# Mean squares of the attention output taken from its transpose

## The diff under test

ScalarE copies the attention output unscaled to zp ("act yT"). TensorE transposes zp into the other half of the PSUM bank, so that tokens are on the partitions and each head's 32 columns lie side by side. ScalarE squares this, scaled so that squares come out divided by 32, into a new buffer sqe whose rows of 33 hold the constant EPS in the last place. VectorE sums each row of 33 into ms. The group-norm weight is now applied by VectorE in the product with the spread gr. All numbers of AT differ, and they are now separate for each of the four streams, where the two sequences had shared theirs; FIRST_AT gets an entry "act yT" at the former place of "act sq", which moves 1.5 later; LATER_GATHERS, which places the table gathers of the later pairs, differs too. The tables in the diff are cut to a few lines.

```diff
-LATER_GATHERS = (7.05, 12.5, 21.34, 22.17, 59.24, 65.47, 86.1, 94.55, 101.98, 104.91, 113.22, 119.36)
+LATER_GATHERS = (13.37, -37.78, 25.64, -16.69, 62.91, 70.54, 74.44, 85.07, 101.13, 106.65, 114.36, 119.54)
...
-    "act sq": ((19.47, 14.9, 15.77), (16.27, 16, 14.51), (19.47, 14.9, 15.77), (16.27, 16, 14.51)),
...
-    "dve ms": ((19.57, 20.38, 20.88), (22.65, 22.83, 20.03), (19.57, 20.38, 20.88), (22.65, 22.83, 20.03)),
...
-    "pe ms": ((18.56, 17.8, 19.86), (20.07, 18.87, 19.61), (18.56, 17.8, 19.86), (20.07, 18.87, 19.61)),
...
+    "act yT": ((17.57, 14.37, 15.63), (16.86, 15.17, 14.38),
+        (20.95, 15.42, 13.27), (14.42, 14.19, 15.54)),
+    "act sq": ((-12.62, -33.1, 20.19), (20.61, 19.35, 15.7),
+        (-39.42, -101.31, 14.01), (14.93, 0.78, 17.16)),
...
+    "dve ms": ((17.84, 19.1, 22.06), (22.82, 19.39, 21.09),
+        (17.81, 19.11, 18.31), (22.4, 23.94, 20.36)),
...
+    "pe ms": ((17.92, 19.18, 17.89), (20.72, 17.29, 18.04),
+        (21.36, 16.96, 17.69), (22.45, 17.13, 19.31)),
...
-        sq = two(sb, "sq", [P, CH, H])
+        sqe = two(sb, "sqe", [P, CH * HEADS, HD + 1])
...
                 yield at("act sq", it, s, h, l)
-                act.wait_ge(y_p[s], nth(k, 2, h))
-                act.activation(sq[s][:, CS[h], :], chunks(bank_a(s, h))[:, 0:2, :], ACT.Square)
-                act.activation(zp[s][:, TS[h]], bank_a(s, h)[:, 0:2 * P], ACT.Copy, scale=param("gn_w", l))\
-                   .then_inc(y_sq[s], 1)
+                act.wait_ge(yt_p[s], nth(k, 2, h))
+                act.activation(sqe[s][:, h * n:(h + 1) * n, 0:HD],
+                               bank_a(s, h)[:, 2 * P:].rearrange("p (n d) -> p n d", d=HD), ACT.Square,
+                               scale=float(HD) ** -0.5).then_inc(y_sq[s], 1)
...
+                yield at("act yT", it, s, h, l)
+                act.wait_ge(y_p[s], nth(k, 2, h))
+                act.activation(zp[s][:, TS[h]], bank_a(s, h)[:, 0:2 * P], ACT.Copy).then_inc(yT_s[s], 1)
...
+                dve.memset(sqe[s][:, :, HD:], EPS)
...
                 yield at("dve ms", it, s, h, l)
-                dve.wait_ge(ms_p[s], nth(k, 2, h))
-                dve.tensor_scalar(ms[s][:, h * n:(h + 1) * n], a[:, 2 * P:2 * P + n], 1.0 / HD, EPS, ALU.mult, ALU.add)\
+                dve.wait_ge(y_sq[s], nth(k, 2, h))
+                dve.tensor_reduce(ms[s][:, h * n:(h + 1) * n], sqe[s][:, h * n:(h + 1) * n, :], axis=AX_X, op=ALU.add)\
                    .then_inc(y_ms[s], 1)
                 yield at("dve z", it, s, h, l)
                 dve.wait_ge(rT_y[s], nth(k, 2, h))
-                link(dve.tensor_tensor(zp[s][:, ts], a[:, 2 * P:], zp[s][:, ts], ALU.mult))
+                link(dve.scalar_tensor_tensor(zp[s][:, ts], a[:, 2 * P:], param("gn_w", l), zp[s][:, ts], ALU.mult, ALU.mult))
...
                 yield at("pe ms", it, s, h, l)
-                pe.wait_ge(y_sq[s], nth(k, 2, h))
+                pe.wait_ge(yT_s[s], nth(k, 2, h))
                 for c in half_chunks(h):
-                    last = mm(a[:, 2 * P + c % 2 * HEADS:2 * P + (c % 2 + 1) * HEADS], sq[s][:, c, :],
-                              const("heads").rearrange("p (n d) -> p n d", d=HD)[:, :, 0])
-                last.then_inc(ms_p[s], 1)
+                    last = pe.transpose(a[:, 2 * P + c % 2 * P:2 * P + (c % 2 + 1) * P], zp[s][:, chunk(c)], eye)
+                last.then_inc(yt_p[s], 1)
```

More of the change, by code:

```diff
@@ L42 @@
 }
-FIRST_GATHERS = ((-15, -13.75, -12.5, -11.25, -10, -8.75, -7.5, -6.25, -5, -3.75, -2.5, -1.25), (-15, -13.75, -12.5, -11.25, -10, -8.75, -7.5, -6.25, -5, -3.75, -2.5, -1.25), (-15, -13.75, -12.5, -11.25, -10, -8.75, -7.5, -6.25, -5, -3.75, -2.5, -1.25), (-15, -13.75, -12.5, -11.25, -10, -8.75, -7.5, -6.25, -5, -3.75, -2.5, -1.25))
-NEXT_GATHERS = ((30, 32.6, 35.2, 37.8, 40.4, 43, 45.6, 48.2, 50.8, 53.4, 56, 58.6), (30, 32.6, 35.2, 37.8, 40.4, 43, 45.6, 48.2, 50.8, 53.4, 56, 58.6), (30, 32.6, 35.2, 37.8, 40.4, 43, 45.6, 48.2, 50.8, 53.4, 56, 58.6), (30, 32.6, 35.2, 37.8, 40.4, 43, 45.6, 48.2, 50.8, 53.4, 56, 58.6))
+FIRST_GATHERS = (
[4 rows of a table added]
+NEXT_GATHERS = (
[4 rows of a table added]
 LAGS = ((0.09, 11.97), (28.45, 40.29))
@@ L48 @@
 AT = {
[4 rows of a table removed]
-    "act qkT": ((-12.08, 10.24, 7.54), (8.14, 11.51, 6.74), (-12.08, 10.24, 7.54), (8.14, 11.51, 6.74)),
[8 rows of a table removed]
-    "dve rope": ((6.97, 8.28, 5.56), (6.37, 7.95, 8.85), (6.97, 8.28, 5.56), (6.37, 7.95, 8.85)),
[6 rows of a table removed]
-    "act spread": ((21.25, 23.28, 21.07), (24.25, 21.09, 20.25), (21.25, 23.28, 21.07), (24.25, 21.09, 20.25)),
-    "pe rT_y": ((24.08, 23.76, 23.24), (23.19, 24.23, 21.95), (24.08, 23.76, 23.24), (23.19, 24.23, 21.95)),
-    "pool gr": ((24.97, 21.59, 25.23), (24.31, 22.36, 19.74), (24.97, 21.59, 25.23), (24.31, 22.36, 19.74)),
@@ L72 @@
-    "pool rstd0": ((54.68,), (57.78,), (54.68,), (57.78,)),
-    "pool rstd": ((64.81,), (70.48,), (64.81,), (70.48,)),
-    "pool rstd_r": ((8.44,), (7.86,), (8.44,), (7.86,)),
[14 rows of a table removed]
[L89 to L107, removed]
+    "pool rstd1": ((-145.21, 3.75, 8.39), (32.6, 1.26, 0.29),
+        (-145.21, 2.07, -0.76), (32.6, 4.2, -1.61)),
+    "pool rstd2": ((2.78, 6.97, 3.95), (4.18, 3.09, 4.04),
+        (2.14, -0.06, 3.03), (0.85, 1.17, 1.73)),
+    "act norm1_T": ((0.92, -75, 0.8), (-0.3, -2.09, 1.12),
+        (0.69, 2.5, -0.44), (0.95, 0.92, 1.86)),
@@ new lines @@
+    "act v": ((10.04, 6.02, 4.81), (5.44, 2.78, 8.58),
+        (8.64, 7.86, 1.95), (8.01, 4.55, 3.29)),
+    "act qkT": ((-123.62, 9.06, -64.05), (8.99, 7.26, -18.25),
+        (-79.85, 9.25, 6.9), (10.59, 6.66, 12.25)),
+    "act yT": ((17.57, 14.37, 15.63), (16.86, 15.17, 14.38),
+        (20.95, 15.42, 13.27), (14.42, 14.19, 15.54)),
+    "act sq": ((-12.62, -33.1, 20.19), (20.61, 19.35, 15.7),
+        (-39.42, -101.31, 14.01), (14.93, 0.78, 17.16)),
+    "act ss1": ((28.58, 24.2, 24.8), (26.87, 25.83, 29.08),
+        (25.31, 24.6, 27.31), (26.47, 28.11, 31.04)),
@@ new lines @@
+    "act xn2": ((-0.33, 1.54, -1.61), (-180.42, -41.23, -45.29),
+        (-3.33, 1.47, -0.21), (-125.39, -45.35, -19.12)),
+    "act norm2_T": ((-27.4, 6.04, -38.44), (3.23, 1.49, 1.76),
+        (-28.18, -44.86, -142.48), (1.78, 0.92, -95.64)),
+    "act gelu0": ((4.69, 7.41, 6.56), (8.45, 4.09, 10),
+        (4.99, 9.68, 5.77), (6.71, 4.59, 3.8)),
+    "act gelu1": ((-191.59, -3.89, 6.55), (-151.98, -104.93, -2.86),
+        (-138.17, -75.98, -83), (-127.6, -113.35, 7.14)),
+    "act ss2": ((17.4, 9.68, 96.5), (10.8, 10.78, 26.39),
+        (9.52, 10.34, 96.5), (10.83, 10.97, 26.39)),
@@ new lines @@
+    "dve xn1": ((-18.29, 1.69, 1.69), (-16.36, -3.53, 4.21),
+        (-176.06, -1.36, 0.04), (-95.81, 0.82, 0.92)),
+    "dve rope": ((6.99, 4.82, 5.87), (5.55, 6.58, 8.83),
+        (9.77, 7.31, 6.49), (5.73, 6.84, 8.94)),
+    "dve sw": ((-83.31, -83.51, -166.12), (-23.96, -111.85, -94.39),
+        (-9.63, -16.76, -17.64), (-87, -37, -170.11)),
+    "dve kv": ((13.37, 8.1, 13.82), (11.63, 9.22, 10.7),
+        (14.25, 12.35, -48.37), (-110.02, 8.65, -111.89)),
+    "dve mask0": ((17.17, 12.29, 16.39), (13.28, 13.45, 11.93),
+        (16.65, 12.85, 11.54), (14.9, 17.85, 12.16)),
@@ new lines @@
+    "dve mask1": ((-2.41, -131.58, -156.93), (-52.73, -149.28, -25.39),
+        (-45.91, -146.85, -28.97), (-72.53, -189.2, -42.27)),
+    "dve ms": ((17.84, 19.1, 22.06), (22.82, 19.39, 21.09),
+        (17.81, 19.11, 18.31), (22.4, 23.94, 20.36)),
+    "dve z": ((24.71, 22.82, 25.28), (26.38, 25.42, 24.64),
+        (22.88, 28.69, 22.2), (23.75, 26.33, 25.99)),
+    "act spread": ((20.43, 19.17, 22.3), (23.79, 23.94, 18.42),
+        (22.31, 19.43, 22.63), (19.74, 22.3, 19.02)),
+    "pe rT_y": ((24.51, 24.35, 24.17), (24.64, 24.66, 22.19),
+        (22.53, 22.25, 20.77), (25.83, 26.44, 21.86)),
@@ new lines @@
+    "pool gr": ((24.97, 25.28, 25.63), (27.86, 26.57, 24.36),
+        (25.24, 25.21, 19.41), (26.26, 28.6, 23.07)),
+    "pool rstd0": ((57.49,), (60.75,),
+        (56.37,), (56.37,)),
+    "pool rstd": ((70.62,), (71.44,),
+        (71.4,), (71.5,)),
+    "pool rstd_r": ((25.59,), (18.16,),
+        (10.48,), (6.35,)),
+    "dve y1": ((26.4, 26.69, 27.55), (30.26, -22.3, 28.83),
+        (27, 31.69, 27.7), (26.36, 27.74, -31.89)),
+    "dve x": ((14.62, 11.15, 13.09), (8.81, 10.84, 11.94),
+        (12.13, 11.97, 13.85), (11.38, 14, 15.8)),
@@ new lines @@
+    "pe norm1_T": ((3.06, 3.75, 0.59), (1.59, 0.82, 0.51),
+        (1.41, 1.71, 2.82), (2.41, 0.56, 1.03)),
+    "pe proj": ((6.87, 6.64, 5.47), (5.49, 7.04, 5.85),
+        (6.34, 4.17, 3.9), (5.13, 3.86, 7.39)),
+    "pe qkT": ((8.99, 8.41, 7.33), (8.67, 11.51, 10.86),
+        (12.13, 8.73, 6.2), (10.47, 7.94, 8.24)),
+    "pe kv": ((-116.74, -90.43, -57.23), (-88.08, -176.06, -27.86),
+        (-60.44, -104.49, -23.93), (-109.63, -152.24, -48.56)),
+    "pe scores": ((16.25, 11.87, 10.24), (12.91, 13.11, 11.6),
+        (15.61, 11.2, 7.58), (13.79, 12.1, 11.51)),
```

(211 more changed lines are left out.)

## The computation

```python
H, HEADS, LAYERS = (128, 4, 3); HD = H // HEADS
def _msr(X, WQ, WK, WV, WG, WO, gnw, gnb, D):
    ...
    A = jnp.einsum('bnsd,bntd->bnst', Q, K) * D[None]
    Y = jnp.einsum('bnst,bntd->bnsd', A, V)
    Y = jnp.transpose(Y, (0, 2, 1, 3))
    m = Y.mean(-1, keepdims=True)
    v = ((Y - m) ** 2).mean(-1, keepdims=True)
    Yn = ((Y - m) / jnp.sqrt(v + EPS)).reshape(X.shape[0], X.shape[1], H) * gnw + gnb
    G = X @ WG
    return G * jax.nn.sigmoid(G) * Yn @ WO
```

## Baseline

| | |
|---|---|
| time, median of three | 2555.06 us |
| profiled execution: own time | 2547.52 us |
| profiled execution: span | 2545.7 us |
| TensorE matmul busy | 2265.3 us (89%), 18308 instructions |
| TensorE weight load busy | 1959.8 us (77%) |
| VectorE busy | 1891.3 us (74%) |
| ScalarE busy | 1551.4 us (61%) |
| GpSimd busy | 1768.4 us (69%) |
| chain that ended last | TensorE 63%, VectorE 13%, ScalarE 7%, GpSimd 6% |

### One profiled run, no edit

How to read it: one execution, slowest core, us unless ns; L and a number is a source line. 1 busy time by engine, 2 the same in 40 slices (tenths; PEclk the granted TensorE clock), 3 DMA queues, 4 the chain that set the end, 5 groups by cost and what they waited for, 6 DMA issues and landing times.

```text
span 2545.7 us, 52614 instructions
## 1 busy us (share of the span) xinstructions
PE 2265.3 (89%) x18308; PEld 1959.8 (77%) x18308; DVE 1891.3 (74%) x5667; ACT 1551.4 (61%) x4990; POOL 1768.4 (69%) x1762
## 2 busy tenths in 40 slices
PE   1479999999999999999999999999999999976665
PEld 0368888887878888888888888888888888766664
DVE  5757878787887878788777787878788887764333
ACT  0246666666767676766676676666666767553332
POOL 5676777777777777777777777777777754334555
PEclk9999999999999999999999999999999999988888
DMA  3552030313131212122212212131311100025665
GB/s 114 172 178 63 27 107 26 107 27 104 28 108 26 84 51 69 64 69 66 69 66 67 69 34 100 27 107 27 107 27 39 29 20 6 4 73 155 176 175 152
DMA packets 110753, 192.19 MB, mean 75 GB/s; under 512 B 24356, under 2 KB 45222, under 8 KB 110384
## 3 DMA queue, kind: packets, MB, share of 16 engines
q1 hardware_dynamic: 66928, 97.96, 11.3%
q0 software_dynamic: 33216, 67.44, 9.5%
q10 hardware_dynamic: 10368, 23.67, 3.3%
HBM read 100.30 MB, written 89.60 MB: 75 GB/s over the span
## 4 chain that ended last, share of the span: by engine, by line
PE 63%; DVE 13%; ACT 7%; POOL 6%; issue 5%; another core or an unknown queue 4%; ACTq 2%; DMA 0%; SPq 0%; DVEq 0%; POOLq 0%
PE psum L1417 54%; PE psum L1438 7%; POOL grams L747 2%; PE psum L1491 2%; POOL gr L782 2%; DVE side_n L1175 2%; ACT hid L903 2%; DVE hid L1224 1%; ACT qm L873 1%; DVE qk L1203 1%; ACT squares L847 1%; ACT qkT L871 1%; DVE qk L1199 1%; DVE hid L1200 1%
## 5 line engine op out<-in xcount | busy, mean ns | idle before, releaser
L747 POOL DMA_INDIRECT grams<-gram_table,idx_all x768 | 785.1, 1022 | 188.7 <-issue 183.2
L1417 PE MATMUL psum<-xT,lw 128*128 128x256 f32 x1920 | 481.6, 385 | 0.2 <-ACT xT L859 0.2
L782 POOL TENSOR_TENSOR gr<-ms,con 128x8 f32<-128x8 f32 x192 | 321.0, 1672 | 150.6 <-DVE ms L1229 144.4
L758 POOL TENSOR_TENSOR rstd<-ss,con 128x2 f32<-128x2 f32 x320 | 235.4, 737 | 240.1 <-ACT squares L847 230.7
L1417 PE MATMUL psum<-lw,hid 128*128 128x129 f32 x3072 | 389.6, 275 | 3.5 <-ACT hid L903 3.4
L1417 PEld LDWEIGHTS psum<-lw,hid 128*128 128x128 f32 x3072 | 369.5, 192 | 13.0 <-issue 5.6
L1417 PEld LDWEIGHTS psum<-xT,lw 128*128 128x128 f32 x1920 | 340.5, 192 | 32.5 <-ACT xT L859 0.3
L903 ACT ACTIVATE hid<-psum,par 128x256 f32<-128x256 f32 x768 | 306.8, 486 | 46.1 <-PE psum L1417 25.6
L1417 PE MATMUL psum<-lw,xT 128*128 128x256 f32 (+1 forms) x1536 | 290.1, 332 | 3.8 <-ACT xT L859 3.1
L859 ACT ACTIVATE xT<-psum,par 128x256 f32<-128x256 f32 x384 | 213.3, 560 | 130.2 <-PE psum L1438 118.9
L1438 PE MATMUL psum<-con,xn 128*128 128x128 f32 x1152 | 240.1, 291 | 42.4 <-ACT xn L884 15.4
(11 more groups left out here) (239 smaller groups left out, 4750.2 us busy)
## 6 DMA issues: line engine op xcount, KB each, us to landing
routed_rows<-pad SPq DMA_DIRECT2D x265, 264.0 KB
grams<-expert_w ACTq DMA_DIRECT2D x45, 321.0 KB
grams<-gram_table,idx_all POOLq DMA_INDIRECT x768
grams<-routed_rows SPq DMA_DIRECT2D x80, 132.0 KB
qm<-expert_w ACTq DMA_DIRECT2D x27, 321.0 KB
xb<-x SPq DMA_DIRECT2D x32, 256.0 KB
lw<-layer_w SPq DMA_DIRECT2D x1, 2503.5 KB, 12.0
routed_rows<-row,slot POOLq DMA_INDIRECT x128
```

The lines of the kernel that those rows point to most:

```text
L747: pool.indirect_dma_start(grams[s][:, g, c, :], None, gram_table, bass.IndirectOffsetOnAxis(ap=idx_all[:, g, at:at + 1], axis=0))\
L758: pool.tensor_tensor(rstd[s][:, CS[h]], ss[s][:, CS[h]], const("half")[:, 0:2], ALU.pow)\
L782: pool.tensor_tensor(gr[s][:, c], ms[s][:, c], const("half")[:, 0:n], ALU.pow).then_inc(y_r[s], 1)
L1417: return pe.matmul(dst, lhsT, rhs, start=start, stop=stop)
```

## A guess before measuring

TensorE, busy 964.8 of 1000 us, was taken as the bound: 2555 - 29 = 2526 us, with little of VectorE's 58 us reaching the end and better order fit and longer path cancelling; range 2504 to 2548 us.

## On the chip

The kernel now needs 1.3% more time.

| | before | changed |
|---|---|---|
| median | 2555.6 us (10 runs) | 2588.6 us (8 runs, 2581.3 to 2597.1) |
| ratio | 1 | 1.0128, 95% interval 1.0108 to 1.0148 |
| profiled execution | 2547.52 us, span 2545.7 | 2592.31 us, span 2590.5 |

A forecast was written before the change was run, and what follows sets the result against it.

The forecast's parts named there:

- TensorE spends 0.22 us instead of 0.37 us on a half: Transposes replacing the 4-column matmuls on TensorE: 0.15 us less for each of 192 groups, 29 us.
- VectorE's two steps grow by 0.30 us for each half: VectorE's sum, 164 to near 400 ns, and product, 419 to about 485 ns: 58 us in all.
- VectorE has 19% idle, so little of that reaches the end: VectorE's 58 us of added work was claimed to fall mostly into its 19% idle time.
- What TensorE saves comes off the end in full: TensorE sets the end, so its saved 29 us were taken whole off 2555 us.
- The path from the output to the power grows by a crossing: Attention output to GpSimd's power: some 0.5 us longer via TensorE, mostly covered by four interleaved streams and the new order.
- The new order fits slightly better: Engine order: a slightly better fit was claimed, without its own size, to cancel against the longer path.
- The rival that was written down: TensorE idles 0.2 us more in each of 192 groups, 38 us: 2564 us; slower by over 0.2% had chance 0.10.

## Review

### Why the prediction was wrong

2526 us were forecast, 29 us faster; the kernel became 33 us slower, ratio 1.0128. The main cause is VectorE's time, at work in four streams that share one fixed order on each engine. The sum over 264 numbers took 423 ns where the step before took 164, and the product with the group-norm weight 476 where it took 419: 61 us of VectorE in all. With both steps cut to about their old length (185 and 416 ns, 57 us less) and everything else as changed, the kernel took 2556.8 us, 1.0007 of the kernel before: 32 of the 33 us came back. That is half of the 62 us between forecast and result. The other half is that TensorE's saving of 29 us did not reach the end: even with VectorE light the kernel was only level with the kernel before.

Step by step:

- *TensorE spends 0.22 us instead of 0.37 us on a half, 29 us in all.* Right as a size: the changed kernel's timeline shows 0.22 us from start to start, the kernel before 0.37.
- *VectorE's two steps grow by 0.30 us for each half.* Right as a size: 0.32.
- *VectorE has 19% idle, so little of that reaches the end.* This is the step that failed first of all. A sum that nobody reads, put 192 times into VectorE's order in the kernel before, holds it for 0.21 us each, 40 us in all, and cost 26 us: 63% (42 to 84% by the interval). In the changed kernel 57 us less gave 32 us: 56% (42 to 67%). The idle time is not room where the work is: VectorE carries out a fixed order, stands idle when the next entry's data isn't there, and whatever comes behind a longer entry is later. TensorE's waits for VectorE rose from 17 to 62 us of 1500 us, and fell to 39 with the two steps short. The Trainium skill states in "TensorE: Matmul & The Clock Gate", section "Architectural detail: the array is 16× 32×32, not 1× 128×128", that ScalarE and VectorE work through their queues strictly first in, first out; the filler's price agrees with that.
- *What TensorE saves comes off the end in full.* This failed too. With one of the two 4-column products left out of the kernel before, TensorE was held 43 us less, start to start, and the kernel took 22 us less, about half (39 to 63%). At 97% busy in the middle, TensorE was still not alone in setting the end. By that rate the change's 29 us were worth about 15 us.
- *The path from the output to the power grows by a crossing; the new order covers it.* In the new order ScalarE's wait for the transposes is covered: without it the ratio was 1.0121 against 1.0128. TensorE's own wait for the copy ahead of the transposes, 22.5 us from 500 to 2000 us, is new, and no run took it away. In the order of before the crossing was not covered: the changed work took 1.074 there, and 1.035 without ScalarE's wait.
- *The new order fits slightly better.* Nothing shows that, and something speaks against it. The work of before takes 1.0232 in the new order. And with VectorE as light as before the changed kernel should have kept TensorE's 15 us, but came out at 1.0007. Some 15 us are missing, and no run says where. The traces show three candidates. Half of it may lie in the first pair, which took 161 us with the heavy and with the light VectorE, and 154 before, at a lower granted clock (0.88 against 0.94 from 100 to 250 us). In the later pairs TensorE's waits changed places: from 500 to 2000 us those for the masked keys qm fell from 23.5 us to 1.8 in the changed kernel with a light VectorE, and those at the transposes of the output (17.9 us) and for the next layer's normalized xn (16.7 us) came in. All kernels in the new order show this wait for the xn that VectorE makes, once in each pair, and none in the old order does. TensorE, VectorE, GpSimd and ScalarE at such a place of the changed kernel (start, length):

```profile
1063.58 0.28 PE L1552 MATMUL psum<-bias,three_bf 128*128 128x129 bf16 x2
1065.26 0.44 PE L1573 MATMUL psum<-con,xn 128*128 128x128 f32 x2 [1.40 <-DVE xn L1271]
```

```profile
1062.78 0.43 DVE L1382 TENSOR_TENSOR X<-psum,Y 128x258 f32<-128x258 f32 x1 [2.17 <-remote]
...
1064.78 0.43 DVE L1271 TENSOR_TENSOR xn<-X,rstd 128x256 f32<-128x256 f32 x1
```

```profile
1064.02 0.73 POOL L889 TENSOR_TENSOR rstd<-ss,con 128x2 f32<-128x2 f32 x1 [2.56 <-ACT squares L978]
```

```profile
1063.24 0.31 ACT L978 ACTIVATE squares<-X 128x129 f32<-128x129 f32 x1 [2.84 <-DVE X L1382]
```

X at 1062.78, its squares at 1063.24, the power at 1064.02, xn at 1064.78, the transposes at 1065.26: a chain of 2.5 us on four engines, with nothing else in TensorE's order in front of the transposes. 1.4 us in each of the 15 later pairs are 21 us, but the waits for qm that went are about as long, so the new wait alone doesn't explain what is missing. Ahead of X VectorE stood idle for 2.17 us, and the profile doesn't name what held it. The kernel before has such a pause in each pair too, but ahead of another entry (VectorE's waits, 500 to 2000 us; first before, then changed):

```profile
DVE kv L1213 <- remote: 27.5, 10, 2.8
DVE X L1382 <- remote: 24.0, 11, 2.2
```

TensorE waited 4.2 us for kv before and 15.3 us for xn in the changed kernel: if these waits go back to the pause, it costs more where it falls in the new order. No run moved these entries alone, so this is read from the traces and not shown.

Taken together: VectorE's time, about +32 us; 29 us of TensorE at about half, -15 us; what is left over, about +16 us, for the new order, the new waits at the transposes and the first pair. That last term is what the measured +33 leaves, and not a measurement of its own.

The rival that was written down, TensorE waiting 0.2 us more in each half for a longer chain (2564 us), had the right sign. TensorE's idle time per half went from 0.38 to 0.71 us (from 500 to 2000 us, idle share times the 11.13 and 11.42 us that a half takes from the fifth pair to the fourteenth), but with the path to the power 0.24 us shorter and VectorE nearly as busy the ratio was 1.0108, and without ScalarE's wait for the transposes 1.0121, so the chain's own length is not shown to have cost anything. The same figures have TensorE busy 10.75 us before and 10.71 us after, not 0.15 less: the end of a matmul is modelled (275 ns long where the next starts 0.11 to 0.13 us later), so each break in the stream counts the whole last one as busy, and the changed kernel has more breaks. Start to start tells the saving, busy time doesn't.

### What to carry to other kernels

Where several engines run fixed, interleaved orders and the busiest is near 97%, price work moved onto a second engine at 81% busy by a share of its time, here 56 to 63%, and not at nothing; a filler instruction that nobody reads measures that share in one run. Saved time on the busiest engine is likewise a share, here about half. Take both from start to start: the filler's record was 293 ns long and held its engine for 210. And when a change adds a crossing between engines, keep both crosses in mind, old work in the new order and new work in the old one: an order laid out for the new work can be a cost of the change too.
